# 32 full tiles with seven extra steps, and a down product of five passes, in a sorted top-2 expert layer

## The edit

Tiles are now cut every 128 pairs of the sorted list, without padding: 32 tiles. A tile in which one expert's range ends and the next begins is done once for the expert of its first row, with the rows behind the range's end left out by the scatter's index, and once more for each expert whose range begins there: seven more steps, one for each of experts 1 to 7, always done. The rows of these steps are copied inside SBUF by the sync engine, from a tile number in a register. All 32 gathered tiles stay in SBUF, so gathers don't wait for buffers. The hidden tile is held as 128 + 48 columns; the 48 are written twice, at column 128 and at 192, and their transpose meets high parts of the 48 rows of w_down in partitions 0 to 47 and low parts in 64 to 111 (the rest zeros), so that one pass makes both products.

```diff
-    NTILE = (PAIRS + E * (P - 1)) // P
-    IH = I // 2
+    NTILE = PAIRS // P
+    NCUT = E - 1
+    NSTEP = NTILE + NCUT
+    IB = I - P
+    DUP = 64
+    AHEAD = 10
...
             def gather(t):
-                if t >= ZB:
-                    pool.wait_ge(zt_ready, t - ZB + 1)
...
-            for t in range(ZB):
+            for t in range(AHEAD):
                 gather(t)
             pool.wait_ge(sidx_done, 1)
             for t in range(NTILE):
-                if t + ZB < NTILE:
-                    gather(t + ZB)
+                if t + AHEAD < NTILE:
+                    gather(t + AHEAD)
+                scatter(t)
+            pool.wait_ge(cut_idx_done, 1)
+            for t in range(NTILE, NSTEP):
                 scatter(t)
...
+            sp.wait_ge(d_lo_done, 2 * KT)
+            for t in range(NTILE):
+                sp.wait_ge(gathered[t], DMA)
+            for j in range(NCUT):
+                sp.dma_start(z_cut[:, j, :], rows_sb[:, bass.ds(cut_at[j], H)]).then_inc(cut_in[j], DMA)
...
-                dve.tensor_tensor(hid[:, t % 2, :], gu_bank[t % 2][:, I:GU], silu_g[:, t % 2, :], ALU.mult
+                dve.tensor_tensor(hid[:, t % 2, 0:I], gu_bank[t % 2][:, I:GU], silu_g[:, t % 2, :], ALU.mult
                                   ).then_inc(hid_done, 1)
+                dve.tensor_tensor(hid[:, t % 2, P + DUP:P + DUP + IB], gu_bank[t % 2][:, I + P:GU],
+                                  silu_g[:, t % 2, P:I], ALU.mult).then_inc(hid_done, 1)
...
             def hid_transposed(t):
-                pe.wait_ge(hid_done, t + 1)
+                pe.wait_ge(hid_done, 2 * t + 1)
...
                 for k in range(KT):
-                    last = pe.transpose(ht_bank[t % 2][:, k * P:(k + 1) * P], hid[:, t % 2, k * IH:(k + 1) * IH],
+                    if k == 1:
+                        pe.wait_ge(hid_done, 2 * t + 2)
+                    last = pe.transpose(ht_bank[t % 2][:, k * P:(k + 1) * P], hid[:, t % 2, k * P:(k + 1) * P],
...
             def down(t):
-                parts = [(ht, w, k) for ht, w in ((ht_hi, w_hi), (ht_hi, w_lo), (ht_lo, w_hi)) for k in range(KT)]
...
+                parts = ((ht_hi, w_hi, 0, P), (ht_hi, w_lo, 0, P), (ht_hi, w_hi, 1, P),
+                         (ht_lo, w_hi, 0, P), (ht_lo, w_hi, 1, IB))
```

More of the change, by code:

```diff
@@ L41, in sorted_ffn_kernel @@
     YB = 8
+    AHEAD = 10
     FAR = 65536.0
     JC = 8
-    assert C == D == 32 and KT == 2 and E == 8 and IH <= P and NTILE < NT40 <= NT
+    assert C == D == 32 and KT == 2 and E == 8 and 0 < IB <= 48 and PAIRS % P == 0
     x_v = x.rearrange("(g q) c t -> (q c) g t", q=Q)
@@ L73, in sorted_ffn_kernel @@
         w_lo = sb("w_lo", [P, KT, E * WE], F32R)
-        xt_sb = sb("xt_sb", [P, KT, TOK])
-        z_rows = sb("z_rows", [P, G, H])
+        rows_sb = sb("rows_sb", [P, NTILE * H])
+        xt_sb = rows_sb[:, 0:KT * TOK].rearrange("p (k n) -> p k n", k=KT)
+        z_rows = rows_sb[:, KT * TOK:KT * TOK + G * H].rearrange("p (g h) -> p g h", g=G)
+        z_in = rows_sb[:, :].rearrange("p (n h) -> p n h", h=H)
+        silu_g = sb("silu_g", [P, 2, I])
         xr_sb = sb("xr_sb", [P, G, E])
@@ L83, in sorted_ffn_kernel @@
         pos_iota = sb("pos_iota", [P, P])
-        pos_h = sb("pos_h", [P, P, JC], F16)
-        tile_iota = sb("tile_iota", [P, NT40])
-        tile_h = sb("tile_h", [P, NT40, 2 * G], F16)
+        hid = sb("hid", [P, 2, H])
+        pos_h = hid[:, :, :].rearrange("p n h -> p (n h)").bitcast(F16).rearrange("p (s j) -> p s j", j=JC)
+        tile_iota = sb("tile_iota", [P, NTILE])
+        tile_h = sb("tile_h", [P, NTILE, 2 * G], F16)
         tok_iota = sb("tok_iota", [P, G])
-        tok_sign = sb("tok_sign", [P, 2, G], F16)
+        tok_pick = sb("tok_pick", [P, 2, G], F16)
         left = sb("left", [P, G, E])
@@ L102, in sorted_ffn_kernel @@
         slot_pos = sb("slot_pos", [P, 2 * G], F16)
-        in_tile = sb("in_tile", [P, NT40, 2 * G], F16)
-        in_tile_tok = sb("in_tile_tok", [P, NT40, 2 * G], F16)
+        in_tile = sb("in_tile", [P, NTILE, 2 * G], F16)
+        in_tile_tok = sb("in_tile_tok", [P, NTILE, 2 * G], F16)
         at_pos = sb("at_pos", [P, 2 * G // JC, P, JC], F16)
[L106 to L114, removed]
+        spare = left[:, :, :].rearrange("p g e -> p (g e)").rearrange("p (n t) -> p n t", t=NTILE)
+        slot_iota = sb("slot_iota", [P, NTILE])
+        cut_far = sb("cut_far", [P, NTILE, NCUT])
+        range_end = spare[:, 0, :]
+        past_end = spare[:, 1, :]
+        cut_round = sb("cut_round", [P, NCUT])
+        cut_tile = sb("cut_tile", [P, NCUT])
+        in_cut = cut_far[:, :, :].rearrange("p t n -> p (t n)").rearrange("p (n t) -> p n t", n=NCUT)
+        row_cut = sb("row_cut", [P, NCUT])
+        cut_pad = sb("cut_pad", [P, 2, NCUT])
+        row_int = sb("row_int", [P, NTILE], I32)
+        magic_l = sb("magic_l", [1, P], F16)
+        magic_r = sb("magic_r", [1, NTILE], F16)
+        row_out = spare[:, 2, :]
+        gather_idx = sb("gather_idx", [P, NTILE], I32)
+        scatter_idx = sb("scatter_idx", [P, NSTEP], I32)
+        exp_cmp = sb("exp_cmp", [P, NTILE, E - 1])
+        exp_sum = spare[:, 3, :]
+        step_off = sb("step_off", [P, NSTEP], I32)
         exp2 = sb("exp2", [P, G])
@@ L132, in sorted_ffn_kernel @@
         y_second = d_stage[:, :, :, :].rearrange("p k e h -> p (k e) h")
+        z_cut = y_second[:, 0:NCUT, :]
         ps_a = four_banks("ps_a")
@@ L137, in sorted_ffn_kernel @@
         gu_bank = [ps_a[:, 2 + n, 0:GU] for n in range(2)]
-        ht_bank = [ps_b[0:IH, n, 0:KT * P] for n in range(2)]
+        ht_bank = [ps_b[:, n, 0:KT * P] for n in range(2)]
         y_bank = [ps_b[:, 2 + n, 0:H] for n in range(2)]
@@ L154, in sorted_ffn_kernel @@
         num_bank = ps_b[:, 2, 0:E]
-        inv_bank = ps_b[:, 3, 0:NT40]
+        inv_bank = ps_b[:, 3, 0:NTILE]
         raw_a = ps_a[:, :, :].rearrange("p k n -> p (k n)")
@@ L199, in sorted_ffn_kernel @@
         sidx_done = sem("sidx_done")
+        cut_idx_done = sem("cut_idx_done")
         weight_done = sem("weight_done")
-        gathered = [sem(f"gathered{n}") for n in range(ZB)]
+        gathered = [sem(f"gathered{t}") for t in range(NTILE)]
         scattered = [sem(f"scattered{n}") for n in range(YB)]
@@ L215, in sorted_ffn_kernel @@
         second_in = [sem(f"second_in{c}") for c in range(TC)]
+        cut_in = [sem(f"cut_in{j}") for j in range(NCUT)]
         sum_done = sem("sum_done")
         stored = sem("stored")
-        CONST_IDENT, CONST_DIAG, CONST_BELOW, CONST_IOTA = 2, 3, 5, 8
+        CONST_IDENT, CONST_DIAG, CONST_BELOW, CONST_IOTA, CONST_STAGE = 2, 3, 5, 9, 10
         def split_piece(n):
@@ L231, in gu_staged, with d_table, d_staged @@
             return gu_stage[:, k, e0:e0 + EH, :, :].rearrange("p e n i -> p e (n i)")
-        def d_table(table, n):
+        def d_table(table, n, ps=slice(0, P)):
             e0, k = split_piece(n)
-            return table[0:IH, k, e0 * WE:(e0 + EH) * WE].rearrange("p (e w) -> p e w", w=WE)[:, :, GU:WE]
-        def d_staged(n):
+            return table[ps, k, e0 * WE:(e0 + EH) * WE].rearrange("p (e w) -> p e w", w=WE)[:, :, GU:WE]
+        def d_staged(n, ps=slice(0, P)):
             e0, k = split_piece(n)
-            return d_stage[0:IH, k, e0:e0 + EH, :]
+            return d_stage[ps, k, e0:e0 + EH, :]
         def columns_first(copy, half, *how):
@@ L275, in _ @@
                 e0, k = split_piece(n)
-                sp.dma_start(d_staged(n), w_down[e0:e0 + EH, k * IH:(k + 1) * IH, :]
-                             .rearrange("e p h -> p e h")).then_inc(d_in[n], DMA)
+                if k == 0:
+                    sp.dma_start(d_staged(n), w_down[e0:e0 + EH, 0:P, :].rearrange("e p h -> p e h")
+                                 ).then_inc(d_in[n], DMA)
+                else:
+                    sp.wait_ge(consts, CONST_STAGE)
+                    for at in (0, DUP):
+                        sp.dma_start(d_staged(n, slice(at, at + IB)), w_down[e0:e0 + EH, P:I, :]
+                                     .rearrange("e p h -> p e h")).then_inc(d_in[n], DMA)
             for c in range(CH):
@@ L281, in _ @@
                              ).then_inc(z_out, DMA)
+            sp.wait_ge(off_done, 2)
+            _, cut_at = nc.values_load_multi_w_load_instructions(
+                step_off[0:1, NTILE:NSTEP], engines=[mybir.EngineType.SP], min_val=0, max_val=(NTILE - 1) * H,
+                skip_runtime_bounds_check_because="a tile number of up to 31")
+            sp.wait_ge(d_lo_done, 2 * KT)
[3 more added lines that the diff above has]
+                sp.dma_start(z_cut[:, j, :], rows_sb[:, bass.ds(cut_at[j], H)]).then_inc(cut_in[j], DMA)
             sp.wait_ge(gu_lo_done, 2 * KT + 1)
@@ L285, in _ @@
             for n in range(YB):
-                sp.wait_ge(scattered[n], len(range(n, NTILE, YB)) * DMA)
+                sp.wait_ge(scattered[n], len(range(n, NSTEP, YB)) * DMA)
             for c in range(TC):
@@ L310, in _ @@
```

(122 more changed lines are left out.)

27 lines of the change are left out of this document (9 added, 18 removed).

## The program it belongs to

```python
w = weights[conditions]                          # 64 x 32 x 32
z = einsum('bct,bcd->bdt', x, w)                 # 2048 tokens of 256
probs = softmax(z @ Wr); top-2 of 8 experts, weights renormalised
h = silu(z @ Wg[e]) * (z @ Wu[e])                # 256 -> 176
y = h @ Wd[e]                                    # 176 -> 256
out = x + sum over the two chosen experts of weight * y      # all float32
```

## The kernel as it stood

| what | value |
|---|---|
| median of three runs | 161.43 us |
| profiled execution, its own time | 161.87 us |
| its span in the trace | 160.1 us |
| PE busy (share of the span) | 120.7 us (75%) |
| DVE / ACT / POOL busy | 89.1 / 75.1 / 82.3 us |
| mean granted clock of PE | 0.89 |
| last matmul starts / lasts | 132.49 / 0.40 us |
| PE busy in 60 to 100 us | 40.00 of 40.00 us, granted clock 1.00 |

### Profiler output for the unedited kernel

One profiled execution on the slowest core, in us unless ns is written; L12 is line 12 of the kernel. 1 busy time (PEld: TensorE's weight loads), 2 busy tenths in 40 slices (PEclk: granted clock), 3 DMA queues, 4 the chain that ended last, 5 costly groups with the idle time before them and its releaser, 6 DMA issues.

```text
span 160.1 us, 3082 instructions
## 1 busy us (share of the span) xinstructions
PE 120.7 (75%) x853; PEld 112.0 (70%) x853; DVE 89.1 (56%) x227; ACT 75.1 (47%) x194; POOL 82.3 (51%) x91
## 2 busy tenths in 40 slices
PE   6689897980799999999999999999998981000000
PEld 6689895770589999999999999999987961000000
DVE  1153878899975554554555545545435440038992
ACT  3115988897145556556565565565535550000000
POOL 2800000005887777777777777777777777400000
PEclk9999999995579999999999999999999998555555
DMA  3989986771333333243333233232334222079996
GB/s 93 262 236 315 347 208 203 274 267 33 98 88 107 101 101 99 67 119 96 113 94 103 84 115 102 71 102 94 113 90 97 100 73 98 1 259 321 378 384 232
DMA packets 20619, 24.59 MB, mean 154 GB/s; under 512 B 2522, under 2 KB 18266, under 8 KB 20604
## 3 DMA queue, kind: packets, MB, share of 16 engines
q1 hardware_dynamic: 12428, 10.63, 21.5%
q0 software_dynamic: 3824, 9.58, 19.7%
q10 hardware_dynamic: 4352, 4.20, 7.6%
HBM read 16.00 MB, written 9.31 MB: 158 GB/s over the span
## 4 chain that ended last, share of the span: by engine, by line
PE 55%; DVE 19%; DMA 11%; issue 5%; POOL 4%; ACT 2%; SPq 2%; POOLq 1%; DVEq 0%; ACTq 0%
PE ps_a L727 22%; PE ps_b L749 16%; PE ps_b L737 6%; PE ps_a L715 5%; DMA gu_stage<-y_dram 4%; DMA x_sb<-x 4%; POOL y_dram L326 3%; PE ps_a L639 3%; DMA y_dram<-cond_diag,scatter_idx 3%; DVE x_sb L609 3%; DVE x_sb L614 3%; DVE w_lo L474 2%; PE ps_b L630 2%; DVE at_pos L536 2%; DVE w_lo L479 1%
## 5 line engine op out<-in xcount | busy, mean ns | idle before, releaser
L319 POOL DMA_INDIRECT xt_sb<-z_dram,gather_idx x39 | 39.0, 1001 | 41.4 <-DVE gather_idx L549 29.8
L326 POOL DMA_INDIRECT y_dram<-cond_diag,scatter_idx x39 | 38.9, 997 | 11.9 <-issue 10.1
L585 DVE TENSOR_TENSOR ht_lo<-ps_b,ht_hi 88x256 fp32r<-88x256 f32 x39 | 16.4, 421 | 25.7 <-ACT ht_hi L412 25.7
L727 PE MATMUL ps_a<-w_hi,zt_hi 128*128 x78 | 23.5, 383 | 0.6 <-ACT zt_hi L393 0.6
L400 ACT ACTIVATE xt_sb<-ps_a 128x176 f32<-128x176 f32 x39 | 12.4, 317 | 23.8 <-PE ps_a L727 23.6
L406 ACT ACTIVATE cond_diag<-ps_b 128x256 f32<-128x256 f32 x39 | 15.0, 384 | 17.9 <-PE ps_b L749 11.7
L578 DVE TENSOR_TENSOR xt_sb<-ps_a,xt_sb 128x176 f32<-128x176 f32 x39 | 13.3, 341 | 16.8 <-ACT xt_sb L400 16.8
L749 PE MATMUL ps_b<-w_hi,ht_hi 88*128 x78 | 18.9, 323 | 1.4 <-ACT ht_hi L412 1.4
L727 PE MATMUL ps_a<-w_lo,zt_hi 128*128 x78 | 19.4, 331 | 0.0
L727 PE MATMUL ps_a<-w_hi,zt_lo 128*128 x78 | 19.3, 328 | 0.0
L715 PE MATMUL ps_a<-ident,xt_sb 128*128 128x128 f32 x78 | 15.4, 280 | 4.4 <-DVE w_lo L562 4.4
(11 more groups left out here) (110 smaller groups left out, 170.2 us busy)
## 6 DMA issues: line engine op xcount, KB each, us to landing
x_sb<-x SPq DMA_DIRECT2D x4, 512.0 KB, 6.7
z_dram<-z_rows SPq DMA_DIRECT2D x4, 512.0 KB, 3.4
gu_stage<-y_dram SPq DMA_DIRECT2D x8, 256.0 KB, 7.5
d_stage<-y_dram ACTq DMA_DIRECT2D x8, 256.0 KB, 7.6
out<-x_sb ACTq DMA_DIRECT2D x8, 256.0 KB, 5.7
gu_stage<-w_gate SPq DMA_DIRECT2D x4, 352.0 KB, 5.5
gu_stage<-w_up SPq DMA_DIRECT2D x4, 352.0 KB, 7.0
d_stage<-w_down SPq DMA_DIRECT2D x4, 352.0 KB
```

The lines of the kernel that those rows point to most:

```text
L319: pool.indirect_dma_start(out=z_in[:, t % ZB, :], out_offset=None, in_=z_dram, in_offset=bass.IndirectOffsetOnAxis(ap=gather_idx[:, t:t + ...
L326: pool.indirect_dma_start(out=y_dram, out_offset=bass.IndirectOffsetOnAxis(ap=scatter_idx[:, t:t + 1], axis=0), in_=y_sb[:, t % YB, :], in ...
L585: dve.tensor_tensor(ht_lo[0:IH, t % 2, :, :].rearrange("p k s -> p (k s)"), ht_bank[t % 2], ht_hi[0:IH, t % 2, :, :].rearrange("p k s -> p ...
L727: last = pe.matmul(gu_bank[t % 2], zt[:, t % 2, k, :], w[:, k, bass.ds(offsets[t], GU)], start=(m == 0), stop=(m == len(parts) - 1))
```

## A guess before measuring

GpSimd's serial gathers and scatters set the end; with seven fewer, TensorE, ending near 129 us, matters again. With 1 to 2 us of delays the last scatter starts 7.1 us earlier: 161.4 - 7.1 = 154.3 us, range 151.5 to 157.2.

## Measured

Run time went up by 1.4%.

The changed kernel is slower: 164.19 us (median of eight runs), and against the kernel before a ratio of 1.0144 (95% interval 1.0082 to 1.0206), about 2.3 us of 161.4. The forecast was 154.3 us.

A forecast was written before the change was run, and what follows sets the result against it.

The forecast's parts named there:

- a gain of 7.1 us: End of kernel: last scatter starts at about 130.4 instead of 137.55 us, so 161.4 falls to 154.3 us.
- 2.15 to 2.2 had been forecast: TensorE's main loop: time per step in us, against 2.21 before, with TensorE ending near 129 us.
- one of five equal passes: TensorE's down passes: one of six goes, saving 0.71 / 6 = 0.12 us a step; no separate price for 48 rows.
- the pass saved would hardly show: TensorE's step: hardly any of the 0.12 us shows, since transposes wait for SiLU and two products.
- the slack left for the second product: Before the second transpose: about 0.2 us of slack, just used up by a second product estimated at 0.2 us.
- Seven issues less on GpSimd: GpSimd's gathers: 32 instead of 39, saving 7 x 1.304 = 9.1 us; last scatter could start at 128.4 us.
- An earlier start of the loop: Routing stage ahead of the loop: five small operations less let TensorE end a little earlier.
- Index work inside the loop: VectorE's new index operations in steps 1 to 6: with the head tiles, TensorE ends 1 to 2 us later.
- the head copies: Sync queue's seven head-tile copies start after the last gather lands; with index work, 1 to 2 us later.
- The loss that was named: Loop: head copies and second product stall each step some 0.3 us, copies several more; about 163 us; slower overall 0.03.

## Afterwards

### Why the prediction was wrong

**The main cause.** The forecast was a gain of 7.1 us; the kernel lost 2.3. The loop's step of TensorE went from 2.21 to 2.35 us, where 2.15 to 2.2 had been forecast: over 39 steps an estimated 6 to 8 us of the 9.4 between forecast and measurement. Two things the change adds hold the step, and they are almost equally long: a down pass over only 48 partitions, and a second product of 48 columns, with a wait for it, ahead of the transposes. With the pass widened to 128 partitions alone the step in the middle was 2.34 us (time 1.0023 of the kernel before), with the second product left out alone 2.34 us (1.0121), with both 2.23 us, and the time then was 158.74 us, 0.983 of the kernel before (0.976 to 0.990). Each hid the other, so undoing one hardly shortened the step.

**The pass of 48 rows was counted as one of five equal passes.** That is the first step that failed: the forecast took away one pass of 0.12 us and gave the short one no price of its own. It started 0.21 us after the pass before it, and the transpose of 128 rows after it another 0.32 us later, where neighbours follow after 0.12. The old kernel with one of its six passes cut from 88 to 48 rows, and nothing else changed, took 2.44 us a step and 164.6 us (ratio 1.0229, 1.0185 to 1.0274). The Trainium skill, page "TensorEngine Tiling (Array Packing)", section "Tiling Modes", says under Key Properties that changing the tiling mode drains TensorE, and lists modes of 128, 64 and 32 rows. The two late starts agree with a drain on entering and on leaving, but the trace does not name a mode, and no run here shows that one was changed. What was measured is that 88 rows ran without a gap (0.12 us a pass) and 48 did not.

**That the pass saved would hardly show was right, but the slack left for the second product was too large.** That is the other step that failed. Six passes end at about the moment when the product does: in the kernel before the load for the first transpose started at 80.73 us, 0.05 us after the product had ended at 80.68. The forecast took 0.2 us of slack because the matmul records run on to 80.89; loads start before those ends. So the second product came on top, 2.34 - 2.23 = 0.11 us a step in the middle once the 48-row pass is out of the way. It did not in the steps of the seven head tiles: there, with the pass widened and the second product still in place, the step was 2.20 us. Why it cost nothing there was not tested. And one of six passes less buys nothing: with both additions undone the passes take 0.59 instead of 0.71 us and the step is 2.23 us, because SiLU, the product and the transposes then set it.

**Seven issues less on GpSimd: right, and worth having.** With both additions undone TensorE's last matmul ended at 133.16 us, no earlier than before (132.89), but the last scatter started at 134.34 instead of 137.55: GpSimd no longer trails behind TensorE, and its last scatters wait over 1 us each for finished tiles instead of following each other after 0.30 us. These 3.2 us account for the gain of that run, 1.7% with a step no shorter than before. In the changed kernel the slower steps take it back.

**An earlier start of the loop: wrong.** The routing lost five VectorE operations, and in the run with the second product left out, whose head is that of the changed kernel, the index for the gathers was ready 0.94 us earlier than before. But the first gather started at 37.54 us, when the store of z had landed, against 37.14 before. In the changed kernel VectorE is not what the first gather waits for.

**Index work inside the loop: right in kind.** Left out down to three operations it gave 1.6 us, or 0.8 us without the other two limits, with intervals that overlap; 1 to 2 us had been allowed for it and the head copies together. With both limits undone and the index work left out, the kernel is at 0.978 of before, about 158 us, so the forecast of 154.3 us was too low by some 3 to 4 us beyond these causes. Of that, the step of 2.23 against 2.15 to 2.2 is an estimated 1 to 3 us. Another 1.2 us was left out of the sum: it let the last scatter start when TensorE ends, and with both additions undone it started 1.2 us after the last matmul (134.34 against 133.16). How the rest divides was not measured.

**The loss that was named: its time came, its mechanism did not.** As a way to lose, the forecast named about 163 us, from head copies and a second product that stall each step by 0.3 us and copies that cost several more. The copies held nothing up that shows: the steps of the head tiles took 2.34 us like the others. The second product was worth 0.11 us a step, and the pass of 48 rows was not named. That the time is close to 163 us is luck.

### What to carry to other kernels

Before packing rows to save a matmul pass, look at the partition counts of the passes that stand next to each other: a pass of 48 rows between passes of 128 cost 0.2 us here, more than the 0.12 us of the pass that was saved, while 88 rows cost nothing extra. Run it over the full height instead, with rows that meet zeros. Other counts were not measured. And when two suspects each change nothing, undo both before clearing them: a loop held by two limits of the same length shows a gain only when both go.

### What was not expected of the hardware

- Reducing a matmul from 88 to 48 rows made a step of the old kernel 0.23 us longer (2.44 against 2.21), at the same granted clock of 1.00 in both stretches.
- The start of a matmul, not its recorded end, tells when the next can follow: passes recorded as 0.28 us long start every 0.12 us. Slack read from ends was too large by about 0.15 us.
- A second product ahead of the transposes cost 0.11 us in the steps whose next weights are placed by a register, and nothing in those where the place is a constant (2.34 and 2.20 us in one run). That the register is the reason was not tested.
